# State-space scan: tiles of 32 channels by four states, scanned in place, with TensorE spreading dt*u and summing the states of four channel groups together

**Profiler page.** One profiled execution on the slowest core, in us unless ns is written; L12 is line 12 of the kernel. 1 busy time (PEld: TensorE's weight loads), 2 busy tenths in 40 slices (PEclk: granted clock), 3 DMA queues, 4 the chain that ended last, 5 costly groups with the idle time before them and its releaser, 6 DMA issues. The chain is left out here.

```text
span 8861.6 us, 97717 instructions
## 1 busy us (share of the span) xinstructions
PE 7679.1 (87%) x26633; PEld 3858.4 (44%) x26633; DVE 5494.4 (62%) x7328; ACT 3348.5 (38%) x5911; POOL 3722.8 (42%) x2384
## 2 busy tenths in 40 slices
PE   7898899858776798989989989899899899849998
PEld 3444444344554343434343434343434343436665
DVE  6666666546112578778777778787878787641112
ACT  2444444520000445454545454445454545311111
POOL 3222222000222456555655556565556565413333
PEclk8999999977877899999999999999999999869999
DMA  4322222131333122222222222222222222222224
GB/s 87 62 61 59 59 59 62 31 117 48 93 98 94 45 65 69 71 69 64 69 73 66 68 67 72 70 61 70 71 63 68 71 70 61 74 83 55 56 57 102
DMA packets 401509, 610.98 MB, mean 69 GB/s; under 512 B 53958, under 2 KB 219142, under 8 KB 400710
## 3 DMA queue, kind: packets, MB, share of 16 engines
q1 hardware_dynamic: 362006, 543.69, 22.9%
q0 software_dynamic: 38960, 60.97, 3.7%
HBM read 505.85 MB, written 105.15 MB: 69 GB/s over the span
## 5 line engine op out<-in xcount | busy, mean ns | idle before, releaser
L1464 POOL TENSOR_TENSOR ss_h<-ss_h,ss_crow 128x1024 f32<-128x1024 f32 x1024 | 2402.7, 2354 | 1926.3 <-ACT ss_hs L1502 980.2
L1704 PE MATMUL ss_ps_y<-ss_h,ss_ident 128*128 128x512 f32 x4096 | 1998.7, 612 | 92.8 <-DVE ss_yT L1665 58.1
L1512 ACT ACTIVATE ss_ps_e<-ss_dt,ss_A 128x512 f32<-128x512 f32 x2048 | 1390.6, 689 | 1356.2 <-DVE ss_h L1638 1341.1
L1621 DVE TENSOR_TENSOR ss_bu<-ss_dtu,ss_ps_b 128x1024 f32<-128x1024 f32 x1024 | 1235.0, 1206 | 735.3 <-PE ss_ps_b L1695 666.7
L1695 PE MATMUL ss_ps_b<-ss_xd,ss_ident 128*128 128x512 f32 x2048 | 1120.2, 629 | 372.1 <-DVE ss_bu L1621 369.5
L1638 DVE TENSOR_TENSOR_SCAN ss_h<-ss_ps_e,ss_hs,ss_bu 128x512 f32<-128x512 f32 x1024 | 1266.3, 1271 | 68.2 <-ACT ss_ps_e L1512 68.2
L1704 PEld LDWEIGHTS ss_ps_y<-ss_h,ss_ident 128*128 128x128 f32 x4096 | 791.9, 195 | 1149.7 <-issue 979.7
L1638 DVE TENSOR_TENSOR_SCAN ss_h<-ss_ps_e,ss_bu 128x512 f32<-128x512 f32 x1024 | 1204.9, 1209 | 88.4 <-ACT ss_ps_e L1512 88.4
L403 ACT ACTIVATE at_pt<-at_psT 128x512 f32<-128x512 f32 (+3 forms) x1536 | 712.1, 490 | 1063.5 <-PE at_psT L575 803.0
L457 DVE TENSOR_REDUCE at_mx<-at_ring 128x1 f32<-128x512 f32 (+3 forms) x1536 | 783.9, 552 | 213.9 <-PE at_ring L548 130.4
L1695 PEld LDWEIGHTS ss_ps_b<-ss_xd,ss_ident 128*128 128x128 f32 x2048 | 363.2, 194 | 986.3 <-DVE ss_bu L1621 762.5
(11 more groups left out here) (242 smaller groups left out, 8865.3 us busy)
## 6 DMA issues: line engine op xcount, KB each, us to landing
ss_crow<-ss_scr SPq DMA_DIRECT2D x1024, 256.0 KB, 3.3
at_scr<-at_parts SPq DMA_DIRECT2D x32, 768.0 KB, 3.9
at_Qs<-at_scr SPq DMA_DIRECT2D x192, 128.0 KB, 4.6
at_Ks<-at_scr SPq DMA_DIRECT2D x192, 128.0 KB, 6.9
ex_w<-ew SPq DMA_DIRECT2D x64, 352.0 KB
ce_w<-cw SPq DMA_DIRECT2D x16, 1024.0 KB, 8.1
ex_w<-ew2T SPq DMA_DIRECT2D x64, 176.0 KB
moe<-sh_zero POOLq DMA_DIRECT2D x1, 8320.0 KB, 32.1
```

The costliest lines, as they stand in the source:

```text
L1464: nc.gpsimd.tensor_tensor(x, x, crow[:, m % CR].unsqueeze(1).broadcast_to([P, PC, CW]), ALU.mult).then_inc(S["g_ok"], 1)
L1512: nc.scalar.activation(ps_e[:, bank(m, i)], dt[:, p, c], ACT.Exp, scale=A[:, d, c, n:n + 1]).then_inc(S["exp_ok"], 1)
L1621: nc.vector.tensor_tensor(bu[:, m % BU], dtu[:, p, PC * r:PC * r + PC], ps_b[:, :].unsqueeze(1).broadcast_to([P, PC, CW]), ALU.mult).then_ ...
L1704: last = nc.tensor.matmul(ps_y[:, i], ident[:, :], h[:, m % H, i], start=(n == 0), stop=False)
```

**Old kernel.**

| what | value |
|---|---|
| median of 3 runs | 8840.71 us (8827.7 to 8846.63) |
| the profiled execution: its own time, its span | 8863.44 us, 8861.6 us |
| busy share of the span: PE, DVE, ACT, POOL | 87%, 62%, 38%, 42% |
| granted TensorE clock, mean of the span | 0.926 |
| state-space stage: first scan, last scan in ss_h (start) | 2957.7 us, 7665.5 us |

**Reference program.**

```python
x_dbl = jnp.einsum('bld,ed->ble', u, xproj_w)             # u: (B, L, 512) after conv and silu
dt = jax.nn.softplus(jnp.einsum('blr,dr->bld', x_dbl[..., :DT_RANK], dt_w) + dt_b)
Bm = x_dbl[..., DT_RANK:DT_RANK + D_STATE]
Cm = x_dbl[..., DT_RANK + D_STATE:]
A = -jnp.exp(A_log)
dA = jnp.exp(dt[..., None] * A)                           # (B, L, 512, 16)
dBu = dt[..., None] * Bm[:, :, None, :] * u[..., None]
def step(h, ins):
    dA_t, dBu_t, C_t = ins
    h = dA_t * h + dBu_t
    y = jnp.einsum('bdn,bn->bd', h, C_t)
    return (h, y)
...
y = jnp.swapaxes(ys, 0, 1) + u * D
y = y * jax.nn.silu(z)
return jnp.einsum('bld,ed->ble', y, out_w)
```

**Modification.** The scanned tiles are laid out anew. A tile has 32 channels by 4 states on the 128 partitions, and a group of four such tiles (all 16 states of 32 channels) is the unit; four groups are one block of 128 channels, and a chunk has 16 groups. For three groups of a block TensorE spreads 32 rows of dt*u over the partitions (rep) and VectorE multiplies them by B4, which DMAs have brought in; for the fourth GpSimd does that product from a spread copy (dur) that DMAs make through DRAM. The product is written into the ring h of 6 groups and the scan overwrites it. dt is spread by DMAs through DRAM too (dtr). After a block's four groups TensorE takes u*D and 16 products with a 128x32 selection matrix, each to 32 of the 128 partitions of ps_y. The diagonal matrices of the convolution and of D come from DRAM instead of being built on VectorE.

```diff
 IC = DI // P
-PC = 2
-PR = IC // PC
-M = PR * NS
+QN = 4
+GC = P // QN
+GB = P // GC
+GN = IC * GB
+M = GN * QN
 XD = DR + 2 * NS
+SLOTS = [g % 6 for g in range(24)] + [g % 5 for g in range(10)] + [g % 6 for g in range(30)]
...
+    E, AR, HG = 4, 2, 6
...
+        dtr, dur = sb("dtr", [P, 2, GB, CW]), sb("dur", [P, CW])
+        B4, C4 = sb("B4", [P, 2, QN, CW]), sb("C4", [P, QN, CW])
+        h = sb("h", [P, HG, QN, CW])
+        hs = sb("hs", [P, GN, QN])
+        ps_y = pb("ps_y", [P, CW])
         ps_e = pb("ps_e", [P, E, CW])
...
+        ps_r = pb("ps_r", [P, CW])
         ps_a = pb("ps_a", [P, AR, CW])
...
+        OWN = {"tensor": spaced("z", 12, 2),
+               "scalar": {**spaced("z", 13, 2), 19: [("zsilu",)]},
+               "vector": {24 + 16 * k: [("gate", k)] for k in range(3)}}
...
+        def freed(b, s, G):
+            at = GN * s + G
+            users = [g for g in range(at - GN * QB, at) if SLOTS[g] == SLOTS[at]]
+            return GN * QB // GB * b + users[-1] // GB + 1
...
                 def main(b, s, m):
+                    q, k = QB * b + s, m // (GB * QN) + 1
+                    if m % (GB * QN) == 0 and k < IC:
+                        dt_in(b, s, k)
                     if m == 0:
...
+                        for half in range(2):
+                            alone(sp, S["g_ok"], 2 * GN * q - 1 + half)
+                            for i, rows in enumerate(copies):
+                                sp.dma_start(C4[rows, 2 * half:2 * half + 2], quads(scr[s % 2, NS:])[i, 2 * half:2 * half + 2]
+                                             .unsqueeze(0).broadcast_to([GC, 2, CW])).then_inc(c_in[half], 16)
+                    if m % (GB * QN) == 10 and k < IC:
+                        du_in(b, s, k)
...
+                def dt_in(b, s, k):
+                    q = QB * b + s
+                    alone(sp, dt_out[k], 16 * q + 16)
+                    alone(sp, S["exp_ok"], M * q + GB * QN * (k - 1))
+                    for rows in copies:
+                        sp.dma_start(dtr[rows, k % 2], scr_dt[s % 2, k].rearrange("(g c) t -> c g t", g=GB)
+                                     ).then_inc(dtr_in[k % 2], 16)
+                def du_in(b, s, k):
+                    q = QB * b + s
+                    alone(sp, du_out[k], 16 * q + 16)
+                    alone(sp, S["bup_ok"], 2 * (IC * q + k))
+                    for rows in copies:
+                        sp.dma_start(dur[rows, :], scr_du[s % 2, k]).then_inc(S["dur_in"], 16)
...
+                def multiply_c(b, s, G, half):
+                    q, j = QB * b + s, tile(b, s, QN * G + 2 * half)
+                    pool.wait_ge(S["h_ok"], j + 2)
                     if s % CH == 0:
...
+                        pool.wait_ge(S["carry_ok"], 2 * GN * carries(b, s) + 2 * G + half + 1)
+                    pool.wait_ge(c_in[half], 16 * QN * (q + 1))
+                    x = h[:, ring(s, G), 2 * half:2 * half + 2]
+                    nc.gpsimd.tensor_tensor(x, x, C4[:, 2 * half:2 * half + 2], ALU.mult).then_inc(S["g_ok"], 1)
+                def multiply_b(b, s, G, half):
+                    q, k = QB * b + s, G // GB
+                    if half == 0:
+                        need(pool, S["sum_ok"], freed(b, s, G))
+                        pool.wait_ge(S["dur_in"], 16 * QN * (IC * q + k + 1))
+                        pool.wait_ge(b_in[s % 2], 16 * QN * (2 * b + s // 2 + 1))
+                    nc.gpsimd.tensor_tensor(h[:, ring(s, G), 2 * half:2 * half + 2],
+                                            dur[:, :].unsqueeze(1).broadcast_to([P, 2, CW]),
+                                            B4[:, s % 2, 2 * half:2 * half + 2], ALU.mult).then_inc(S["bup_ok"], 1)
                 def main(b, s, m):
...
+                    G = m // QN
+                    if G % GB == 0 and m % QN == 0:
+                        multiply_b(b, s, G + GB - 1, 0)
+                        multiply_b(b, s, G + GB - 1, 1)
+                    if m % 2 == 0:
+                        multiply_c(b, s, G, m % QN // 2)
...
+                    need(act, S["h_ok"], j - E + 1)
+                    nc.scalar.activation(ps_e[:, m % E], dtr[:, k % 2, G % GB], ACT.Exp, scale=A[:, d, G, n:n + 1]
+                                         ).then_inc(S["exp_ok"], 1)
...
+                def multiply_b(b, s, G):
+                    q, c = QB * b + s, G // GB
+                    dve.wait_ge(S["rep_full"], product(b, s, G) + 1)
+                    if G == 0:
+                        dve.wait_ge(b_in[s % 2], 16 * QN * (2 * b + s // 2 + 1))
+                    need(dve, S["sum_ok"], freed(b, s, G))
+                    nc.vector.tensor_tensor(h[:, ring(s, G)], ps_r[:, :].unsqueeze(1).broadcast_to([P, QN, CW]),
+                                            B4[:, s % 2], ALU.mult).then_inc(S["bu_ok"], 1)
+                def keep(b, s, m):
+                    if s % CH == 0:
+                        G, n = m // QN, m % QN
+                        dve.wait_ge(S["h_ok"], tile(b, s, m) + 2)
+                        nc.vector.tensor_copy(hs[:, G, n:n + 2], h[:, ring(s, G), n:n + 2, CW - 1]
+                                              ).then_inc(S["carry_ok"], 1)
                 def main(b, s, m):
...
+                    q, j = QB * b + s, tile(b, s, m)
+                    G, n = m // QN, m % QN
+                    following, done = shifted(b, s, m, QN), shifted(b, s, m, -2)
+                    if G % GB == GB - 1:
+                        dve.wait_ge(S["bup_ok"], 2 * (IC * q + G // GB) + n // 2 + 1)
+                    elif n == 0:
+                        dve.wait_ge(S["bu_ok"], product(b, s, G) + 1)
+                    if n == 0 and s % CH:
+                        dve.wait_ge(S["carry_ok"], 2 * GN * carries(b, s) + 2 * G + 2)
+                    dve.wait_ge(S["exp_ok"], j + 1)
+                    x = h[:, ring(s, G), n]
+                    nc.vector.tensor_tensor_scan(x, ps_e[:, m % E], x, hs[:, G, n:n + 1] if s % CH else 0.0, ALU.mult, ALU.add
+                                                 ).then_inc(S["h_ok"], 1)
+                    if n % 2 == 0 and done:
+                        keep(*done)
+                    if n == 0 and following and (G + 1) % GB != GB - 1:
+                        multiply_b(following[0], following[1], following[2] // QN)
...
+                        k = op[1]
                         dve.wait_ge(S["z_ok"], q + 1)
...
+                        dve.wait_ge(S["sum_ok"], IC * q + k + 1)
+                        y = u[:, p, k] if d == 0 else u[:, p, k, ::-1]
+                        nc.vector.tensor_tensor(y, ps_y[:, :], sz[:, k], ALU.mult).then_inc(S["gate_ok"], 1)
...
+                def spread(b, s, G):
+                    q, c, g = QB * b + s, G // GB, G % GB
+                    if g == 0:
+                        pe.wait_ge(S["dtu_ok"], IC * q + c + 1)
+                    need(pe, S["bu_ok"], product(b, s, G))
+                    nc.tensor.matmul(ps_r[:, :], rep[:, g, :], dtu[:, s % 2, c], start=True, stop=True
+                                     ).then_inc(S["rep_full"], 1)
+                def sum_n(b, s, G):
+                    q, c = QB * b + s, G // GB
+                    need(pe, S["gate_ok"], IC * q + c)
+                    nc.tensor.matmul(ps_y[:, :], skipd[:, s // CH, c, :], u[:, s % 2, c], start=True, stop=False)
+                    for n in range(QN):
+                        if n % 2 == 0:
+                            pe.wait_ge(S["g_ok"], 2 * GN * q + 2 * (G + GB - 1) + n // 2 + 1)
+                        for g in range(G, G + GB):
+                            rows = slice(GC * (g % GB), GC * (g % GB) + GC)
+                            last = nc.tensor.matmul(ps_y[rows, :], sel[:, :], h[:, ring(s, g), n], start=False,
+                                                    stop=(n == QN - 1))
                     last.then_inc(S["sum_ok"], 1)
...
                 def main(b, s, m):
...
+                    ahead, behind = shifted(b, s, m, 2 * QN), shifted(b, s, m, -GB * QN)
+                    if m % (GB * QN) == 0 and behind:
+                        sum_n(behind[0], behind[1], behind[2] // QN)
+                    if m % QN == 0 and ahead and (m // QN + 2) % GB != GB - 1:
+                        spread(ahead[0], ahead[1], ahead[2] // QN)
...
+        "rep": np.tile(ident.reshape(P, GB, 1, GC), (1, 1, QN, 1)).reshape(P, GB, P),
+        "sel_n": np.tile(np.eye(GC, dtype=np.float32), (QN, 1)),
...
```

More of the change, by code:

```diff
@@ L1253, in state_space @@
[L1253 to L1264, removed]
+        FIN = {"vector": {8: [("gate", 3)], 11: [("add", 0)], 12: [("add", 1)]},
+               "tensor": {9: [("out", 0)], 10: [("out", 1)]}}
@@ new lines, in state_space @@
+        OWN = {"tensor": spaced("z", 12, 2),
+               "scalar": {**spaced("z", 13, 2), 19: [("zsilu",)]},
+               "vector": {24 + 16 * k: [("gate", k)] for k in range(3)}}
+        NORM = {"vector": {17: [("out_stat",)]}, "gpsimd": {22: [("out_stat",)]},
```

(114 more changed lines are left out.)

187 lines of the change are left out of this document (67 added, 120 removed).

**Outcome.** New time over old: 1.0203, so slower.

The changed kernel took 9027.1 us (median of 4 runs, 9008.49 to 9044.06) against 8843.67 us (median of 4); the ratio is 1.0203, with a 95% interval of 1.017 to 1.0237. The forecast was 7975 us. The profiled execution took 9044.06 us, its span is 9042.3 us.

A forecast was written before the change was run, and what follows sets the result against it. GpSimd's loop, 115 to 120 us a chunk, with VectorE close behind at 108, was to bound the stage; 121 us a chunk with allowances, from 148.1, gives 32 x 27 = 865 us less: 7975 us, range 7760 to 8260.

The forecast's parts named there:

- TensorE is the fullest engine before, and the change takes it off the path: State-space stage: TensorE, 914 us busy in 1000, falls from 135 to some 70 us a chunk and stops being the limit.
- The sums on 32 partitions each: TensorE's 64 sums a chunk go to four groups of 32 partitions, overlap, and shrink from 62 us to about 17.
- the attention's product that it went by: Attention products of the sums' shape: 335.7 us busy where 3072 records of 514 ns add up to 1579, so they overlap.
- The spreads of dt*u: On TensorE, 12 spreads a chunk replace 32, at 0.98 us per 512-column product: about 19 us less.
- VectorE's work falls from 117 to 108 us a chunk: State-space stage: VectorE keeps 64 scans, 77.5 us; products take 27 instead of 39 us; gates, norms and carries make up 108.
- The 2048-element products: On VectorE, twelve a chunk at about 2.27 us replace 32 at 1.206: 27 instead of 39 us.
- GpSimd's loop of products and of waits for the sums that free its slots, with VectorE close behind, is the new limit at about 121 us a chunk: State-space stage: GpSimd's work about 106 us plus 2 to 3 us idle at four blocks, 115 to 120; 121 taken with allowances.
- The warning in the prediction: Sums do not overlap, GpSimd waits 14 us at each block: 162 us a chunk, kernel about 9290 us; slower given 0.06.

**Why the prediction was wrong.**

**TensorE is the fullest engine before, and the change takes it off the path: right.** The prediction expected its work to shrink from 135 to some 70 us a chunk. It shrank to 89 (2843 us over 32 chunks), at a granted clock of 0.75 in the stage, where it had 0.98. The sums on 32 partitions each did overlap: 4096 records of 720 ns are 2949 us in sum and 600 us busy, 18.7 us a chunk where 17 were forecast (the ratio of the attention's product that it went by, 336 us busy of 1579, gives 13). The spreads of dt*u were mis-sized: 12 of them take 18.3 us a chunk (587 us over 32), where 12 times 0.98 are 11.8, as many run at the lower clock. VectorE's waits for TensorE's spreads fell from 667 to 61 us. The Trainium skill, TensorE: Matmul & The Clock Gate, in Part 3 on packing small matmuls, says that matmuls on separate 32 by 32 tiles of the array can run at the same time; the trace agrees for products that each write 32 of the 128 partitions.

**VectorE's work falls from 117 to 108 us a chunk: right in direction, mis-sized.** It fell to 112 (3592 us over 32). The 2048-element products took 2.274 us, as estimated. The missing 4 us are about what the 512 carry copies (two elements per partition, for the next chunk's start) spend waiting for GpSimd: some 125 of their 199 us, 3.9 us a chunk.

**GpSimd's loop of products and of waits for the sums that free its slots, with VectorE close behind, is the new limit at about 121 us a chunk: wrong.** The loop itself was sized well: 104 us of work a chunk (3328 over 32) and 11.7 us of waits for slots (373 over 32), 116 where 115 to 120 were forecast. But a chunk took 152.9 us (4894 over 32). GpSimd waited another 1156 us for VectorE's scans and carry copies, which the prediction put at nothing. With a quarter of GpSimd's product by C left out, 551 us of its work, the changed kernel took 8888.7 us, only 138 us less.

**The step that failed is the one that was not there: ScalarE.** The prediction added up each engine's work and looked for the fullest; ScalarE, at 496 us busy in 1000, was never looked at. It took it for granted that once TensorE was relieved VectorE's scans would come in time. But ScalarE's list is worked in order, and the exponentials that the scans need lie behind drains, steps that take from PSUM the projections that TensorE has yet to make. The change halved the unit of the schedule, from a step of two scans (4.6 us) to a tile of one, and put these drains one to three tiles behind TensorE's work (z and u one), where they had stood two steps behind. TensorE reaches z and u only when VectorE is at that same tile, as the spread of dt*u ahead of them waits for VectorE's product; TensorE's spreads waited 1530 us for it in the stage. So ScalarE stood up to 14.3 us at a drain, where 4.3 us had been the longest, the exponentials written ahead ran out (PSUM holds four tiles, some 7 us of VectorE's work), and VectorE waited.

**The main cause of the slowdown is this wait: 1044 us in which VectorE stood before exponentials, against 157 us before.** That is 32.6 us a chunk, where the forecast of 121 missed the measured 152.9 by 31.9; that the two are so close is partly chance, as 4.9 us a chunk of this wait were there before and smaller terms were off as well. Three runs show it. The changed kernel with the same instructions, but with the drains 5 to 8 tiles behind TensorE and TensorE's projections placed later and further apart, took 8449.0 us (0.954 of the kernel before), and the wait fell to 121 us. With ScalarE's drains alone moved later (and the work on dt that follows from them), the wait fell to 83 us and the kernel took 8711.3 us (0.984). And the kernel before, with nothing changed but ScalarE's drains moved up beside TensorE's work, took 10474.8 us, with 2422 us of that wait; these drains stand closer than the changed kernel's, so it shows the cause and not its size.

**What remains between 8449 and the forecast 7975 us** is not settled in full. In the kernel with both lists moved, a chunk takes 135.7 us (4341 over 32), of which VectorE works 114.0. It waits 327 us in all for spreads, 183 us for sums that free slots and 121 us for exponentials. Three things in its trace bear on these waits, none tested alone. TensorE is full for some 20 us at a time where its projections are bunched (21.00 us busy from 5057 to 5078 us). GpSimd waits 655 us for slots, 5.1 us a block, where 2 to 3 were forecast; its loop comes to 124 us a chunk, and leaving a quarter of its product by C out gave 132 us more. And ScalarE waits 211 us, about once a chunk, for the transfer that spreads dt, where it waited 11 us in the changed kernel. The price of the lower clock was not isolated. The clock is not the main cause, since this kernel won 578 us with the clock at 0.77 in the stage, against 0.75.

**The warning in the prediction was the wrong one.** It feared that the sums would not overlap and GpSimd would wait for them, 9290 us. The sums overlapped; the time ended on that side by another way, through ScalarE.

**What to carry to other kernels.**

When a change cuts the unit in which engines keep step, every distance in the schedule that was written in that unit shrinks in time; write them again, above all those between a producer and an in-order engine that also feeds the critical one. Forecast from the waits, not only from the fullest engine: for each engine that feeds the path, ask what stands ahead of its next useful instruction, who produces that, and whether its buffers (here four tiles, some 7 us) last that long. Look at the longest single wait and not only at the sum: ScalarE's waits at the drains rose only from 1000 to 1246 us with the change, but the longest from 4.3 to 14.3 us; with both lists moved it was 3.4 us. Moving drains later needs banks: with two, part of the wait moved to the producer (VectorE's waits for spreads rose from 61 to 603 us), so both lists have to be spaced together. And an engine that is far from full on average can still be the limit for a stretch where its work is bunched.

**What the runs showed of the hardware.**

VectorE's copy of two elements per partition takes 145 ns as a rule and up to 2307 ns when a GpSimd product is under way. In the changed kernel's timeline one of 1.77 us and one of 1.86 us:

```profile
4832.80 1.77 DVE L1693 COPY ss_hs<-ss_h 128x2 f32<-128x2 f32 x1
...
4839.63 1.86 DVE L1693 COPY ss_hs<-ss_h 128x2 f32<-128x2 f32 x1
```

lie in a stretch in which GpSimd worked without a pause:

```profile
4832.21 11.71 POOL L1529 TENSOR_TENSOR ss_h<-ss_h,ss_C 128x1024 f32<-128x1024 f32 x5
```

Each ends where one of GpSimd's five products of 2.34 us does (4832.21 + 2.34 = 4834.55, and 4832.21 + 4 x 2.34 = 4841.57, against 4834.57 and 4841.49). The same value taken as a maximum of two inputs from SBUF took up to 2286 ns; on ScalarE, in the kernel before, the same copy took 177 to 208 ns. The scans beside it, which have one input in PSUM, kept their 1.2 us. The Trainium skill, SBUF — State Buffer, under Who interferes with whom, says that a VectorE copy in a two-port mode, or an instruction with two SBUF inputs beside a GpSimd instruction that reads SBUF, blocks until the other ends. The waits of both forms agree with it; that the copy ran in a two-port mode is not shown by the trace.

TensorE's granted clock fell from 0.98 to 0.75 in the stage as its busy share fell from 90% (4262 of 4713 us) to 58% (2843 of 4894): a lone spread of two records took 1.02 to 1.13 us at 2.4 GHz (1.13 us from 4701.48 us, where the granted clock is 1.00) and 2.07 to 2.08 us at 1.2 GHz (2.07 us from 4785.66 us, where it is 0.50). Most of the slow ones came right after TensorE had stood 3.8 to 20.6 us, though not after each such pause: one after 3.82 us, at 5878.70 us, took 1.12 us.

```profile
4785.66 2.07 PE L1763 MATMUL ss_ps_r<-ss_dtu,ss_rep 128*128 128x512 f32 x2 [12.06 <-DVE ss_h L1685]
```
